# Reordered front norms and transposes, a weight sum in PSUM, and a later expert-gate layer in an adaLN block

## The edit

The filler matmuls ahead of `queries_keys(1)`, `input_T(3)`, `gated_weights_T` and `attended_T(B - 1)` go, and those ahead of `ffn1(0)` are 1 in place of 3. On TensorE `input_T(1)` comes ahead of the rest of the modulation, `local_scores(0, 1)` ahead of `gated_weights_T`, and in the loop `local_scores(1, i)` ahead of `gate_hidden(i - 2)`. On ScalarE the fourth norm and the third modulated input come ahead of `front_values(1)`. `gate_hidden` writes `MB[1]` for every batch, with waits to match. The first batch's second weight sums experts in `TB[1]` (PSUM) in place of SBUF, and its last two experts follow the attended rows of the last batch.

```diff
@@ ScalarE, front
             front_queries_keys(1)
+            normed(LN1, 3)
+            modulated(2)
             front_values(1)
-            normed(LN1, 3)
             front_latents(1)
-            modulated(2)
             modulated(3)
@@ VectorE, whole_experts_2
+                if b == 0:
+                    dve.wait_ge(p_ready[3], B)
                 for e in experts:
...
-                    sum_ = MB[0][:] if b >= 2 else W2_part[:]
+                    sum_ = MB[0][:] if b >= 2 else TB[1][:] if b == 0 else W2_part[:]
@@ VectorE, loop
-                if i == B - 1:
-                    whole_experts_2(0, range(EW // 2, EW))
                 dve.wait_ge(pv_done, i + 1)
...
+            whole_experts_2(0, range(EW // 2, EW))
             mixed_2(0)
@@ TensorE, helpers
                 if b == 3:
                     pe.wait_ge(q_ready, 2)
-                    keep_warm(FILL_XT, TB[0])
...
             def latent_values_sum(b):
                 pe.wait_ge(pl_ready, 2 * b + 2)
+                if b >= 2:
+                    pe.wait_ge(hid_summed, b - 1)
...
             def attended_T(b):
...
-                elif b < B - 1:
-                    pe.wait_ge(hid_summed, b)
...
             def gate_hidden(b):
...
+                pe.wait_ge(rem_g_ready, min(b + 2, B))
                 if b >= B - 2:
-                    pe.wait_ge(rem_g_ready, B)
                     pe.wait_ge(g_rows_ready, b)
-                mm(GATE_HIDDEN[b][:, 0:S], ...)
+                mm(MB[1][:, 0:S], ...)
@@ TensorE, order
             local_scores(0, 0)
+            input_T(1)
             pe.wait_ge(mod_rest_loaded, 16)
             for n_, k in enumerate((3, 4, 2, 5), 2):
                 last = modulation(n_, k)
             last.then_inc(mod_done, 1)
-            input_T(1)
-            keep_warm(FILL_QK)
             queries_keys(1)
...
             pe.wait_ge(s_low[1], 1)
-            keep_warm(FILL_W, SC[0])
+            local_scores(0, 1)
             gated_weights_T()
-            local_scores(0, 1)
             values_gates(2)
...
+                if i >= 1:
+                    local_scores(1, i)
                 if i >= 2:
                     gate_hidden(i - 2)
                 if i >= 1:
-                    local_scores(1, i)
                     attended_T(i - 1)
...
-            keep_warm(FILL_MIX, TB[1])
+            keep_warm(FILL_MIX)
             ffn1(0)
             mix_2(0)
             gate_hidden(B - 2)
-            keep_warm(FILL_ATT, TB[1])
             attended_T(B - 1)
```

More of the change, by code:

```diff
@@ L40 @@
 WARM = (11, 0, 1)
-FILL_GATES, FILL_MIX, FILL_ATT = 3, 3, 5
-FILL_QK, FILL_XT, FILL_W, FILL_LAT, FILL_ST = 3, 3, 2, 3, 3
+FILL_GATES, FILL_MIX = 3, 1
 EPS = 1e-5
@@ L225, in adaln_block @@
         MIX1, MIX2, HIDDEN, OUT, BACK = SC[0], SC[1], SC[2:4], TB[0], TB[1]
-        GATE_HIDDEN = [MB[0]] * (B - 2) + [MB[1]] * 2
         GATE = [SC[0][:, 0:PASSES + EW]] * 2 + [MB[1][:, S:S + PASSES + EW]] * (B - 2)
@@ L427, in gate_relu @@
                         act.wait_ge(ffn_loaded[n], 16)
-                nc.scalar.activation(relu_h[:], GATE_HIDDEN[b][:, 0:S], ACT.Relu, bias=N_["gate_b1"],
+                nc.scalar.activation(relu_h[:], MB[1][:, 0:S], ACT.Relu, bias=N_["gate_b1"],
                                      accum_out=hsum[:, b:b + 1]).then_inc(hid_summed, 1)
@@ L1040, in gate_hidden @@
                         pe.wait_ge(ffn_loaded[n], 16)
+                pe.wait_ge(rem_g_ready, min(b + 2, B))
                 if b >= B - 2:
-                    pe.wait_ge(rem_g_ready, B)
                     pe.wait_ge(g_rows_ready, b)
-                mm(GATE_HIDDEN[b][:, 0:S], N_["gate_w1T"], h2T[:, b], start=True, stop=True).then_inc(hid_done, 1)
+                mm(MB[1][:, 0:S], N_["gate_w1T"], h2T[:, b], start=True, stop=True).then_inc(hid_done, 1)
             def keep_warm(n, to=SC[2]):
```

## What the kernel has to compute

```python
h = layernorm(x) * (1 + ca) + sa
x = x + ga * attn(h)          # 16 heads of 8: local window attention (32) + latent attention, gated
h = layernorm(x) * (1 + cb) + sb
x = x + gb * ffn(h)

def ffn(x):                   # F = 512, E = 8
    h = relu(x @ gate_w1.T + gate_b1)
    g = (h @ gate_w2.T + gate_b2).mean(axis=1)          # one weight per batch row and expert
    mW1 = W1 + einsum('be,efh->bfh', g, TW1);  mb1 = b1 + g @ Tb1
    mW2 = W2 + einsum('be,ehf->bhf', g, TW2);  mb2 = b2 + g @ Tb2
    return gelu(x @ mW1.T + mb1) @ mW2.T + mb2
```

## Where the time went without the edit

| | |
|---|---|
| time, median of 3 runs | 112.07 us (111.92 to 112.88) |
| the profiled execution | 111.94 us, span 110.2 us on the slowest core |
| granted TensorE clock, 8 cores | 0.995 to 1.000 |
| busy on that core | PE 101.0, PE weight loads 66.9, VectorE 79.5, GpSimd 57.8, ScalarE 48.9 us |
| chain that ended last | PE 55%, VectorE 22%, issue 7%, DMA 6%, ScalarE 3%, GpSimd 3% |

### One profiled run, no edit

The page is one execution under the profiler, slowest core; times in us unless marked ns, Lnnn a source line. Parts: engine busy times, 40 slices in busy tenths (PEclk is TensorE's granted clock), DMA queues, the critical chain, the costliest instruction groups (busy, mean ns, idle before and its releaser), DMA issues.

```text
span 110.2 us, 4328 instructions; the slowest of 8 cores (109.1 to 110.2 us)
## 1 busy us (share of the span) xinstructions
PE 101.0 (92%) x1841; PEld 66.9 (61%) x1841; DVE 79.5 (72%) x185; ACT 48.9 (44%) x115; POOL 57.8 (53%) x78
## 2 busy tenths in 40 slices
PE   5977999999989999998999989999898999999970
PEld 2356756467865766685666756788534577565650
DVE  0527798783079696397996969989997898997801
ACT  0421564843481045603545125647355745293250
POOL 2403469999600067600005999269997828469000
PEclk9999999999999999999999999999999999999999
DMA  2994260615234215240335100000000001001011
GB/s 71 120 278 166 45 178 15 176 36 181 68 125 140 62 49 150 67 132 0 107 89 149 48 0 6 0 6 0 6 0 0 3 0 51 3 0 48 0 48 48
DMA packets 3663, 7.35 MB, mean 67 GB/s; under 512 B 573, under 2 KB 2237, under 8 KB 3645
## 3 DMA queue, kind: packets, MB, share of 16 engines
q1 hardware_dynamic: 3069, 6.72, 22.1%
q10 hardware_dynamic: 576, 0.37, 1.3%
HBM read 6.56 MB, written 0.52 MB: 64 GB/s over the span
## 4 chain that ended last, share of the span: by engine, by line
PE 55%; DVE 22%; issue 7%; DMA 6%; ACT 3%; POOL 3%; POOLq 1%; ACTq 1%; DVEq 0%
DMA attn_in<-in_attn_pack 6%; PE TB L1004 6%; PE TB L958 6%; PE SC L943 5%; DVE W_part L649 4%; PE MB L975 4%; DVE lrec L739 4%; PE TB L1138 3%; POOL W_part L329 3%; DVE MB L649 3%; PE SC L1125 3%; DVE mx L592 3%; PE SC L1096 2%; PE MB L985 2%; PE MB L1024 2%
## 5 line engine op out<-in xcount | busy, mean ns | idle before, releaser
L285 POOL TENSOR_TENSOR ve<-mv,eps_row 128x2 f32<-128x2 f32 x8 | 1.6, 197 | 26.2 <-DVE mv L556 26.2
L599 DVE TENSOR_TENSOR SL<-SC,mx 128x512 f32<-128x512 f32 x16 | 11.1, 692 | 4.2 <-PE TB L958 3.6
L592 DVE TENSOR_REDUCE mx<-SC 128x8 f32<-128x512 f32 x16 | 10.9, 681 | 1.9 <-PE SC L943 1.8
L502 ACT ACTIVATE PT<-TB 128x512 f32<-128x512 f32 x16 | 8.9, 596 | 5.7 <-PE TB L958 5.7
L329 POOL TENSOR_TENSOR W_part<-W_part,W_scaled_act 128x512 f32<-128x512 f32 x6 | 8.4, 1401 | 4.9 <-DVE W_part L794 2.3
L305 POOL TENSOR_TENSOR KM<-K_ch,const_in 128x1024 f32<-128x1024 f32 x3 | 5.7, 1895 | 9.8 <-PE SC L943 9.8
L958 PE MATMUL TB<-const_in,SL 128*128 128x128 f32 x64 | 9.1, 280 | 0.6 <-ACT PT L502 0.3
L1004 PE MATMUL TB<-VBD,PT 128*32 128x36 f32 x480 | 9.6, 247 | 0.0
L1004 PEld LDWEIGHTS TB<-VBD,PT 128*32 128x32 f32 x480 | 9.1, 124 | 0.8 <-issue 0.4
L332 POOL TENSOR_TENSOR W_term<-TW_whole,g_rows 128x512 f32<-128x512 f32 x8 | 9.2, 1154 | 0.0
L473 ACT ACTIVATE u<-SC,mb 128x256 f32<-128x256 f32 x16 | 6.5, 470 | 5.7 <-PE SC L1125 5.7
(11 more groups left out here) (170 smaller groups left out, 225.0 us busy)
## 6 DMA issues: line engine op xcount, KB each, us to landing
TW_whole<-in_TW_whole SPq DMA_DIRECT2D x4, 352.0 KB
TW<-in_TW_rows SPq DMA_DIRECT2D x4, 352.0 KB
TW_whole<-in_TW_whole SPq DMA_DIRECT2D x4, 160.0 KB
TW<-in_TW_rows SPq DMA_DIRECT2D x4, 160.0 KB
x_all<-in_x_rows SPq DMA_DIRECT2D x4, 128.0 KB, 6.8
out_rows<-x_all SPq DMA_DIRECT2D x4, 128.0 KB, 1.7
ffn_in<-in_ffn_pack SPq DMA_DIRECT2D x1, 416.6 KB
attn_in<-in_attn_pack SPq DMA_DIRECT2D x1, 257.0 KB, 6.9
```

The costliest lines, as they stand in the source:

```text
L502: nc.scalar.activation(PT[:, q].rearrange("p k s -> p (k s)"), TB[q % 2][:], ACT.Exp).then_inc(p_ready[q], 1)
L592: nc.vector.tensor_reduce(mx[:, q, :], SC[q][:].rearrange("p (h j) -> p h j", h=8), AX.X, ALU.max).then_inc(mx_ready[q], 1)
L599: nc.vector.tensor_tensor(SL[:, q, :].rearrange("p (w h c) -> p h w c", w=2, h=8), SC[q][:].rearrange("p (h w c) -> p h w c", w=2, h=8), b ...
```

## Expected

TensorE and VectorE were taken to bound the kernel in turns: TensorE up to 29 us, VectorE from 64 us. Gains of 2.0 + 0.5 + 1.9 = 4.4 us off 112.07 gave 107.7 us, range 106.4 to 110.0.

## On the chip

Faster: a run takes 3.6% less time than it did.

The changed kernel takes 108.27 us (median; 107.27 to 109.69) against 112.0 us, a ratio of 0.9635 with a 95% interval of 0.955 to 0.972. Medians here take in every execution, while a ratio with an interval leaves out those in which cores of a die or all of them ran some per cent slower than in the others (here the one of 109.69 us), so it is not the quotient of the two medians (0.967). The profiled execution took 107.27 us with a span of 105.5 us on its slowest core; the eight cores lie between 104.0 and 105.5 us, at granted clocks of 0.996 to 1.000.

A forecast was written before the change was run, and what follows sets the result against it.

The forecast's parts named there:

- the front: Chain up to 29 us on TensorE: three filler bursts go, useful work fills their waits for ScalarE; 2.0 us counted in full.
- the middle: Before the first batch's gate first layer, local scores fill TensorE's 0.57 us wait for ScalarE's copy; 0.5 us.
- the end: First batch's second-weight sums on VectorE and the attended rows' new place: 2.6 us less, of which 1.9 us kept.
- three sums: First batch's later three weight sums on VectorE: 4.85 us in SBUF becomes 2.25 us in PSUM, 2.6 us less.
- the last norm: At the end, it would wait about 0.7 us because GpSimd's own sums do not shrink as much.
- the order of the attended rows: At the end, attended rows come before two of the sums, so the second layer has nothing left to wait for.
- The strongest way to no gain: Fillers' waits stay idle, TensorE's clock falls in the gaps, GpSimd's sums hold the end: 112.3 us; within 1% 0.05.

## Review

### Why the prediction was right, and which steps of it missed

The forecast was 107.7 us, in a range of 106.4 to 110.0: 2.0 us from the front, 0.5 from the middle and 1.9 at the end, 4.4 us in all. The median came to 108.27 us, 3.7 us under before. A core gained 4.51 us (96.29 to 91.78 us from the start of its first local scores to the end of its last residual, the median of eight): 1.70 in the front, 0.50 in the middle, 2.29 at the end and 0.02 behind it. That 4.4 lies so near to 4.51 is in part luck: the front was taken 0.3 us too high and the end 0.4 us too low, and the two misses cancel.

**The main cause is the first batch's second-weight sum in PSUM,** which gave half of a core's gain. The forecast took three sums from 4.85 to 2.25 us, because the same operation with its sum in PSUM ran in 0.75 us while GpSimd was adding. They measured 2.25 us. The row shown for that premise starts at 94.69 us, and GpSimd's three additions end at 94.88; the row ahead of it lies wholly beside them and bears the premise out, and an earlier one shows two of these sums with both inputs in SBUF while GpSimd stood (kernel before):

```profile
88.91 1.53 DVE L649 SCALAR_TENSOR_TENSOR W_part<-TW_whole,g_rows,W_part 128x512 f32<-128x512 f32 x2
...
93.80 0.75 DVE L649 SCALAR_TENSOR_TENSOR MB<-TW_whole,g_rows,MB 128x512 f32<-128x512 f32 x1
```

The kernel before with the PSUM sum alone (and the filler matmuls behind the loop cut to 1, as the change has them) took 94.02 us a core, 2.27 less, and 109.33 us beside 112.03 in time. The whole change with the sum in SBUF again took 93.80 us on the one core that kept its clock in the trace, 2.0 us more than the 91.78 us of the whole change; the seven other cores lost clock as well, and that kernel took 111.61 us (median; 110.69 to 119.41) beside 111.65 us of the kernel before. What makes the sum slow is two inputs from SBUF beside GpSimd's own work: with both in SBUF, one of these operations took 1.65 us, with one in PSUM 0.76 us, and before, with GpSimd idle, two of them with both inputs in SBUF took 1.53 us together. The Trainium skill states this in SBUF — State Buffer, "Who interferes with whom": a VectorE instruction with two SBUF inputs contends with a GpSimd instruction that reads SBUF, one with at most one SBUF input, outside the modes that use two ports, does not. By that rule, the trace agrees, 1.65 against 0.76 us.

**The step that missed upward: the end.** The forecast cut the 2.6 us of the three sums to 1.9, since GpSimd's sums "do not shrink as much" and the last norm would wait 0.7 us for it. That 0.7 us did not come: from the second layer to the end the kernel took 22.50 us before and 22.48 after. GpSimd's four products and sums for the second batch shrank from 11.0 to 9.8 us, and to 9.8 us also with the PSUM sum alone, as VectorE no longer stood in their way. Of the 2.6 us the end kept 2.29.

**The step that was wrong: the order of the attended rows.** The forecast had them come before two of the sums "so the second layer starts with nothing left to wait for". With those two sums put back ahead of them, and the sum still in PSUM, the way from the last batch's reciprocal to the first batch's second layer took 10.49 us, and 10.48 us with the change. VectorE does the same work in either order, and TensorE can go on only with the summed weight, for which it still waits 0.24 us in the changed kernel. With the sum in SBUF and the rows early, TensorE stood 1.72 us for that weight, and its clock fell behind that on seven of eight cores.

**The term that was over-sized: the front.** It counted the three fillers' 2.01 us in full and got 1.70 us. Of the missing 0.3 us, 0.15 is the four transposes of the gate rows, which take 0.59 us of the chain at their new place and 0.44 before; the rest was not traced. It takes both halves of the edit: with the fillers put back in the new order a core gained about 0.23 us there (4.25 to 4.11 us up to the second local scores, 11.79 to 11.70 us from there to the first latent transposes), with the fillers taken out of the old order 0.38 us on the cores that kept their clock, and with both 1.70 us. The forecast was right that the reorder ends the waits that the fillers covered: with the fillers alone gone TensorE stood 0.66 and 0.74 us for ScalarE at two of their three places, and in the changed kernel at none.

**The middle** came as forecast: 0.50 us. It lies at the place named, where TensorE stood 0.57 us for ScalarE's copy and now computes local scores: from the transposes ahead of that copy to the third batch's reciprocal the chain took 9.56 us before and 9.07 after.

**The strongest way to no gain** was idle time, a falling clock and GpSimd at the end. Its first half is real: the fillers alone taken out of the old order gave 114.77 to 119.51 us, and the trace shows a core at half clock for some 10 us behind a 0.66 us wait. The change fills the two waits in the front, and its mean granted clocks stayed at 0.993 to 1.000 in all executions. That no long wait is left would be saying too much: at 68 us four of its cores stand 0.66 or 0.67 us for VectorE, and no clock falls. What decides is not shown.

**What the sum left out** is that some cores fall behind the others. The profiled execution gained 4.7 us, as much as its cores did; the 0.8 us between a core's 4.51 and the median's 3.7 comes from the three other executions, whose longest spans were 106.4 to 107.9 us in place of 105.5. What held those cores is not shown.

### What to carry to other kernels

Where VectorE runs a chain of two-input sums beside GpSimd, look for rows of the same operation with one input in PSUM: here it halved VectorE's time (1.65 to 0.76 us) and shortened GpSimd's too, for one PSUM bank that nothing else needed in that stretch once the fillers there were moved or cut. Before a filler matmul goes, put useful work into the wait that it covers; the fillers alone taken out cost 2.8 to 7%, the work and the removal together gained 1.7 us a core. Judge a reorder by events on each core beside the time: the median time here showed 3.7 of 4.5 us, and with the front's fillers back in the new order it rose only from 108.27 to 108.67 us, where a core lost 1.8 us.

### What the runs showed of the hardware that was not expected

- A short wait can cost half the clock on some cores and not on others. Behind a 0.66 us wait at 14 us, one core of eight in one trace ran at half clock from some 15.5 to 25.8 us and lost 4 us; behind a 1.72 us wait at 79 to 81 us, seven of eight did and lost 1.3 to 1.9 us each. With five fillers ahead of the latter wait (0.65 us left of it) none did in the trace. In the changed kernel four cores waited 0.66 or 0.67 us at 68 us and none fell; the row of the slowest:

```profile
68.66 0.66 PE L956 MATMUL TB<-const_in,SL 128*128 128x128 f32 x4 [0.67 <-DVE SL L597]
```

  The Trainium skill, in TensorE: Matmul & The Clock Gate, "Part 1: The HAM clock gate (the "warmup" mystery)", has the clock gated by how busy the array has been of late. By that the runs agree, as the half clock comes behind waits, but why one core falls and its neighbour with the same wait doesn't is not shown here.
- In the new front some cores stand in the middle of the third batch's value matmuls, with no releaser in the trace. In the kernel after, on the core with the longest span:

```profile
24.68 0.33 PE L865 MATMUL TB<-wg,hT 128*32 128x32 f32 x16 [0.41 <-issue]
```

  Other kernels in this order show 0.70, 0.80 and 0.52 us at this same place of the program, on one or two of eight cores; in the kernel before, the stretch took 11.79 to 11.80 us on all eight. On the core shown it is 0.6 us longer than on the median core, of the 1.0 us by which its total exceeds the median. With the two sums put back ahead of the attended rows, one core stood 1.56 us in the same way at 36 us, and its clock then fell to half for some 3 us. What these waits are was not tried, and stays open.
